# Reordering the end of an attention and mixture-of-experts kernel: VectorE's order, and loads moved to GpSimd's queue

**Profiler page.** How to read it: one execution, slowest core, us unless ns; L and a number is a source line. 1 busy time by engine, 2 the same in 40 slices (tenths; PEclk the granted TensorE clock), 3 DMA queues, 4 the chain that set the end, 5 groups by cost and what they waited for, 6 DMA issues and landing times.

```text
span 940.3 us, 16349 instructions
## 1 busy us (share of the span) xinstructions
PE 847.4 (90%) x5643; PEld 321.5 (34%) x5643; DVE 735.6 (78%) x862; ACT 685.9 (73%) x1487; POOL 429.4 (46%) x653
## 2 busy tenths in 40 slices
PE   1697689999989999999999999999999999999883
PEld 1442221111133434443433443433443433343221
DVE  7847768999967789787777798787777897877285
ACT  2322027888878888888888888888888887888861
POOL 0042445668453746446543535445624436354301
PEclk9755559999999999999999999999999999999986
DMA  5377402221145353624242534234342624121460
GB/s 122 100 238 181 111 22 74 75 78 53 44 133 158 99 177 102 187 70 140 93 137 80 163 103 124 84 101 128 98 135 67 193 75 127 52 86 63 110 182 23
DMA packets 71584, 103.18 MB, mean 110 GB/s; under 512 B 12735, under 2 KB 47711, under 8 KB 71503
## 3 DMA queue, kind: packets, MB, share of 16 engines
q1 hardware_dynamic: 54436, 49.57, 18.6%
q0 software_dynamic: 14720, 51.57, 18.0%
q10 hardware_dynamic: 2346, 1.00, 0.5%
HBM read 75.03 MB, written 30.76 MB: 113 GB/s over the span
## 4 chain that ended last, share of the span: by engine, by line
PE 47%; ACT 21%; issue 10%; POOL 10%; DVE 9%; DMA 1%; SPq 1%; ACTq 0%; POOLq 0%; DVEq 0%
PE bank L772 12%; PE bank L726 12%; ACT shared L1139 12%; PE bank L797 8%; ACT shared L1120 7%; PE bank L809 5%; POOL slot_rows L1651 5%; PE bank L761 2%; DVE row_max L1325 2%; PE bank L674 1%; PE bank L688 1%; PE bank L663 1%; PE bank L704 1%; PE bank L655 1%; DVE work L1494 1%
## 5 line engine op out<-in xcount | busy, mean ns | idle before, releaser
L1325 DVE TENSOR_REDUCE row_max<-bank 128x1 f32<-128x1024 f32 x512 | 615.8, 1220 | 161.1 <-PE bank L726 156.9
L1139 ACT ACTIVATE shared<-bank 128x512 f32<-128x512 f32 x1024 | 541.7, 611 | 109.1 <-PE bank L761 104.0
L726 PE MATMUL bank<-KS,QS 48*128 48x512 bf16 x1024 | 313.4, 397 | 25.1 <-DVE row_max L1325 15.2
L761 PE MATMUL bank<-QS,KS 51*128 51x512 bf16 x1024 | 320.0, 387 | 8.3 <-DMA QS<-max_parts 1.1
L772 PE MATMUL bank<-shared,VS 128*32 128x512 f32 x2048 | 275.2, 610 | 1.2 <-ACT shared L1139 1.1
L726 PEld LDWEIGHTS bank<-KS,QS 48*128 48x128 bf16 x1024 | 60.3, 95 | 300.0 <-issue 152.3
L1634 POOL COPY VS<-V 128x32 f32<-128x32 f32 x128 | 25.1, 210 | 206.8 <-PE bank L772 206.5
L761 PEld LDWEIGHTS bank<-QS,KS 51*128 51x128 bf16 x1024 | 70.9, 93 | 82.2 <-ACT shared L1139 64.5
L1664 POOL DMA_INDIRECT shared<-weight_rows,weight_row x72 | 69.5, 965 | 53.7 <-DMA shared<-weight_rows,weight_row 40.2
L1120 ACT ACTIVATE shared<-bank,shared 128x128 f32<-128x128 f32 x288 | 82.4, 368 | 13.9 <-PE bank L797 13.9
L1676 POOL DMA_INDIRECT y_rows<-shared x72 | 73.2, 1017 | 32.5 <-POOL shared L1673 18.9
(11 more groups left out here) (220 smaller groups left out, 504.8 us busy)
## 6 DMA issues: line engine op xcount, KB each, us to landing
slot_rows<-shared SPq DMA_DIRECT2D x1, 4644.0 KB, 15.6
shared<-slot_rows SPq DMA_DIRECT2D x24, 193.5 KB
attn_sums<-sums SPq DMA_DIRECT2D x120, 32.0 KB
q_parts_rows<-parts SPq DMA_DIRECT2D x24, 128.0 KB, 2.9
k_parts_rows<-parts SPq DMA_DIRECT2D x12, 256.0 KB, 3.9
KS<-k_parts_rows SPq DMA_DIRECT2D x32, 96.0 KB
QS<-max_parts SPq DMA_DIRECT2D x192, 2.0 KB
work<-attn_sums SPq DMA_DIRECT2D x6, 512.0 KB, 4.6
```

Of the source, the lines that this page charges most:

```text
L726: last = mm(bank[:, 2 * (i % 2) + c, :], QS[rows, q:q + P], KS[rows, k:k + CH], start=True, stop=True)
L761: mm(logits_bank(t, u, wide, steps), KS[rows, k:k + P], QS[rows, q:q + CH], start=True, stop=True).then_inc(tile_ready, 1)
L1139: nc.scalar.activation(probs[:, t % 2, u, :], logits_bank(t, u, wide, steps), ACT.Exp).then_inc(tile_out, 1)
L1325: v_.tensor_reduce(row_max[:, half, n:n + 1], two_banks(2 * (i % 2)), AX_X, ALU.max).then_inc(item_read, 1)
```

**Timings so far.**

- time, median of three: 940.48 us
- the profiled execution's own time: 942.13 us
- its span in the profile: 940.3 us
- TensorE busy: 847.4 us (90%)
- VectorE busy: 735.6 us (78%)
- ScalarE busy: 685.9 us (73%)
- GpSimd busy: 429.4 us (46%)
- granted TensorE clock, mean: 0.931

**Computes.**

```python
xp = xn + positions
Q, K, V = heads(xp @ Wq.T + bq), heads(xp @ Wk.T + bk), heads(xp @ Wv.T + bv)   # 16 heads of 8 channels
attn = softmax(Q @ K.T * factor)
z = xp + (attn @ V) @ Wo.T + bo
attention = (z - mean(z)) / sqrt(var(z) + eps) * gamma + ln_beta
ffn = sum over the 2 best of 8 experts e of: relu(xn @ w1[e] + b1[e]) @ w2[e] + b2[e]
```

**Patch.** VectorE's order becomes: divide the other groups' sums, reciprocals of half 0, set 0, scale half 0, set 1, reciprocals and scaling of half 1, then statistics of half 0 and of half 1, and only then the rows of half 0 and of half 1. The other groups' sums and set 1 are loaded from GpSimd's queue, right after the split of the last window's maxima; set 0 stays in SyncE's. On TensorE the moves and the projection of half 0 come one step of window 31 later each. GpSimd's addition of the last batch's bias (`add_bias(LAST)`) goes to the start of its last unit, and the end of the roots of half 0 has a semaphore of its own (`roots_made`).

```diff
+            def load_results(eng, s):
+                for b in range(B):
+                    dst = batch_of(V, b) if s else channels(b)
+                    eng.dma_start(dst, y_rows[(s * B + b) * S:(s * B + b + 1) * S].rearrange(
+                        "(t p) d -> p t d", p=P)).then_inc(y_in[s], 16)
...
-                            load_results(0)
+                            load_results(sp, 0)
...
-                    sp.wait_ge(sums_stored, (NW - NC) * (U * 16) + CREDIT_SUMS)
-                    sp.wait_ge(outT_ready, B - 1)
-                    for m, dst in ((1, denom), (0, numer)):
-                        sp.dma_start(dst[0:LATE_ROWS], attn_sums[m, B - 1, 0:LATE_ROWS]).then_inc(sums_in, 16)
-                    sp.wait_ge(v_staged, NU * STEPS)
-                    load_results(1)
...
                         if t == 4:
                             project_others(0)
+                        if t == 5:
                             move_shares(0, slice(0, CH), 1)
-                        if t == 6:
+                        if t == 7:
                             project_last(0, 1)
...
-                        dve.wait_ge(sums_in, B * 32)
+                        dve.wait_ge(others_in, 32)
...
-                        dve.wait_ge(row_std, h + 1)
+                        dve.wait_ge(row_std if h else roots_made, 1)
...
+                    other_quotients()
+                    dve.wait_ge(sums_out, NW - 1 + CREDIT_PAIR)
+                    v.reciprocal(inverse[:, 0, :], sums[:, 0, :]).then_inc(shares_ready, 1)
                     dve.wait_ge(beta_added, B)
                     dve.wait_ge(result_ready, LAST + CREDIT_RESULT)
                     add_results(0, range(B))
-                    other_quotients()
-                    dve.wait_ge(sums_out, NW - 1 + CREDIT_PAIR)
-                    v.reciprocal(inverse[:, 0, :], sums[:, 0, :]).then_inc(shares_ready, 1)
-                    add_results(1, range(0, 2))
                     scale_sums(0, slice(0, CH), 1)
-                    add_results(1, range(2, B))
-                    half_statistics(0)
-                    half_normalise(0)
+                    add_results(1, range(B))
                     for n, cols in enumerate(LAST_COLS):
                         dve.wait_ge(last_sums, n + 1)
                         v.reciprocal(inverse[:, 1, cols], sums[:, 1, cols]).then_inc(shares_ready, 1)
                     for n, cols in enumerate(LAST_COLS):
                         scale_sums(1, cols, 2 + n)
+
+                    half_statistics(0)
+                    half_statistics(1)
+                    half_normalise(0)
                     half_result(0)
-                    half_statistics(1)
                     half_normalise(1)
                     half_result(1)
...
                         split_max(2 * u + 1)
+                        if u == NU - 2:
+                            add_bias(LAST)
...
-                    add_bias(LAST)
                     split_max(NW - 1)
+
+                    pool.wait_ge(sums_stored, (NW - NC) * (U * 16) + CREDIT_SUMS)
+                    pool.wait_ge(outT_ready, B - 1)
+                    for m, dst in ((1, denom), (0, numer)):
+                        pool.dma_start(dst[0:LATE_ROWS], attn_sums[m, B - 1, 0:LATE_ROWS]).then_inc(others_in, 16)
+                    pool.wait_ge(v_staged, NU * STEPS)
+                    load_results(pool, 1)
                     inverse_roots(LAST, slice(0, HT))
-                    nc.gpsimd.memset(spare[:], 0.0).then_inc(row_std, 1)
+                    nc.gpsimd.memset(spare[:], 0.0).then_inc(roots_made, 1)
```

More of the change, by code:

```diff
@@ L220, in build @@
         last_rows_in = sem("last_rows_in")
+        roots_made = sem("roots_made")
         last_sums = sem("last_sums")
@@ L223, in build @@
         x_added = sem("x_added")
+        others_in = sem("others_in")
         shares_ready = sem("shares_ready")
@@ L539, in load_blocks @@
                         sp.dma_start(XR[:, i % 4], slot_rows[rows].rearrange("(t p) c -> p t c", p=P)).then_inc(block_rows_in, 16)
[L541 to L547, removed]
                     def load_sums(b):
```

**Estimate beforehand.** The prediction took the chain of waits through SyncE's queue, VectorE, then TensorE as the bound. It summed 940.5 - 5.5 + 3 - 0.4 = 937.6 us and predicted 937.3 us, range 932.5 to 941.5.

**After the run.** The kernel needs nearly the same time, 0.38% more.

The changed kernel is slower: 946.15 us, the median of 20 executions (940.20 to 947.90), against 941.69 us of the kernel before in the same sessions (936.18 to 945.15); the ratio is 1.0038, 95% interval 1.002 to 1.0057, so the loss is small but clear of the noise. Five of its 20 executions took 940.2 to 940.8 us; only one execution of each kernel was traced, so what those five did otherwise is not known. The profiled execution took 942.50 us, with a span of 940.7 us, and is thus one of the shorter ones. Its stretch up to the last row maxima (`neg_max`, for window 31) was 4.1 us shorter than in the profile of before (870.58 against 874.68). In all seven profiles of this study that moment lies between 870.58 and 875.88 us, with and without the moved `add_bias`, so it is a spread between executions.

A forecast was written before the change was run, and what follows sets the result against it.

The forecast's parts named there:

- The stop of ScalarE inside window 31: Inside window 31, ScalarE idles 7.43 us while TensorE waits for VectorE's quotients and reciprocals; about 5.5 us should go.
- The delay of window 31 by the loads: Ahead of window 31, sums and part of set 1 share full DMA engines, delaying it 3 us (2 to 5).
- the strongest way to a slower kernel: Ahead of window 31, GpSimd's queue takes the larger DMA share, delaying maxima 10 us: about 945 us; slower had chance 0.08.
- The last part: At the end, no 4.3 us delay of half 1's reciprocals, but half 0's roots and rows cost 3.9: gain 0.4 us.

**Why the prediction was wrong.**

The kernel became slower, 946.15 us against 941.69, where 937.3 with a range of 932.5 to 941.5 was forecast (the sum behind it gave 937.6). The main cause is the row maxima of window 31, six loads of 2 KB, which TensorE must have before the window's first logits: they stand in SyncE's queue behind set 0, and once GpSimd's queue had 2.8 MB in flight, SyncE's got almost nothing at first (6 packets against 106 from 884.5 to 886 us of the trace) and then one 0.5 KB packet for each 3.6 KB packet of GpSimd's (256 against 252, 343 against 345). TensorE waited 11.36 us for them instead of 1.11. With only set 1 put back into SyncE's queue that wait fell to 4.97 us and the time to 939.91 us; with the loads alone moved to GpSimd's queue and nothing reordered the wait was 11.95 us and the time 952.58 us; with the maxima ahead of all large loads there was no wait and the time was 935.55 us. Not all of it is the place behind set 0: with set 0 out of SyncE's queue and the maxima issued while GpSimd's loads filled the engines, they landed 6.0 us after their last issue, against 12.4 us in the change and 1.5 us with all loads back in SyncE's queue.

Point by point:

- The stop of ScalarE inside window 31 (7.43 us, behind TensorE, which waited for VectorE's quotients and reciprocals), of which 5.5 us were to go: right. From the window's first logits to the copy of its sums the trace has 21.57 us instead of 26.74, a gain of 5.17 us. It would have been larger without the wait ahead of it: with the maxima ahead of all large loads the same stretch took 20.11 us (893.86 to 913.97).
- The delay of window 31 by the loads, put at 3 us (2 to 5): this term is the one that failed; it measured 10.25 us (28.41 us instead of 18.16 from the last row maxima to the first logits). The step was to divide the bytes that move ahead of the maxima by the rate of the full engines, 297 GB/s, as if SyncE's queue kept its own share: 0.8 MB of sums and "part of set 1". SyncE's queue did not keep such a share, not even by bytes: GpSimd's 2.8 MB went by while it moved some 0.6 MB (884 to 899 us). That GpSimd's queue would take the larger share and hold the maxima back by 10 us, for about 945 us, was in the prediction as the strongest way to a slower kernel, and it is what happened: its 10 us measured 10.25, its 945 us 946.15. The sum was made without it. The chances were less wrong than the time: the measured ratio, 1.0038, still lies within 0.5%, which had 0.56, though on the slower side.
- The last part, put at a gain of 0.4 us: right, 0.58. VectorE starts half 1's reciprocals 0.83 us after the first copy of the sums begins, not 4.70, but then waits 1.57 us for GpSimd's roots and does half 0's rows (2.48 us) after half 1's statistics; the 4.05 us of both had been put at 3.9. Filling the waits of one half with the other half's rows gained almost nothing there, since the same work came back at the end of the chain.
- Sum of the measured terms: 10.25 - 5.17 - 0.58 = +4.50 us, and the medians differ by 4.46.

The new order itself does not cost: with all loads back in SyncE's queue it took 939.59 us (ratio 0.9984, interval 0.9959 to 1.0008). Nor do early loads of the sums harm in themselves: with the maxima ahead of all large loads, and the sums still early in GpSimd's queue, it took 935.55 us. They harm through what they push aside.

**What to carry to other kernels.**

Before moving a large load to another queue to start it earlier, list what small, urgent transfer is in flight at that time and behind what it stands; let it be issued ahead of the large ones (here: maxima in SyncE's queue, all large loads in GpSimd's, 935.55 us against 946.15). When two queues meet on full DMA engines, count packets and their sizes in each, not bytes: here the queue with the small packets got about as many packets as the other (343 against 345), for a time far fewer (6 against 106), and so an eighth of the bytes or less. And a wait that ends early on one engine is worth only what the next wait on the chain leaves of it.

**What the runs showed of the hardware that was not expected.**

- For rows of 512 bytes the size of a packet went with the queue. Set 1, rows of 512 bytes, issued by SyncE into `V` went in packets of 0.5 KB (2786 packets for 1.37 MB, 894 to 899 us with only the sums on GpSimd's queue); set 0, rows of the same size, issued by GpSimd into `XN`, where the rows do not even lie side by side, in packets of 3.7 KB (319 packets for 1.18 MB, 889 to 893 us with all large loads on GpSimd's queue). The other groups' sums, rows of 4 KB, went in packets of 3.7 KB from SyncE's queue too (170 packets for 0.63 MB, 892 to 895 us of the kernel before).
- The total rate hardly depended on it: 297 GB/s with SyncE's small packets alone (885 to 890 of the kernel before), 294 GB/s with both queues (890 to 895 of the change).
- Small transfers issued alone in SyncE's queue, into engines filled by GpSimd's, had their first packet some 5 us after the first issue (888.20 us; no packet up to 893), and so had each of the six after its own; issued while the engines moved only 40 GB/s, the first packet came after 1.3 us.
- The wait costs a little twice: in the change TensorE, after it had stood idle from 887.6 us on, had a granted clock of 0.65 from 890 to 895 and of 0.50, the lower level of 1.2 GHz, from 895 to 905, and the first two groups of eight products of window 31 took 1.93 us each, where later ones took 1.06. The kernel before paid something like it inside window 31, where its granted clock fell to 0.61 from 905 to 910, with two waits of TensorE for VectorE of 2.0 us each.
